# Graph network, two layers: the second engine that copies node columns, and what is rearranged around it

## The diff under test

ScalarE gets column copies as well: the eighth tile of groups 2, 4 and 6 of a turn in layer 0 and of groups 4 and 6 in layer 1. VectorE keeps two tiles a turn (groups 3 and 5, its copies now ahead of the addition of the same step). GpSimd's indirect transfers so fall from 54 to 51 in a turn of layer 0 and to 52 in one of layer 1. VectorE loads the seven window places of a turn with one register load instead of one for each group. In layer 1 the loads of the index lists are issued four groups ahead of the other loads. In the batches `x` is no longer turned by TensorE (the projection takes the turned table and the sums together, with weights stacked to 128 rows, and the bias comes from a matmul of its own), ScalarE makes all the copies out of PSUM that VectorE shared, and `x_b` is loaded one batch ahead. `AT_kept` and `picked_up` are new semaphores, and `W_sum_x` holds `W` turned twice, one half scaled by 1 + eps. The setup loads more places and keeps some of them in tiles that are used later for something else.

```diff
-VEC_PICKED = {3: (0, 0, 0, 1, 1, 1, 2, 2), 6: (2, 3, 3, 3, 4, 4, 5, 5)}
-PICKED = VEC_PICKED
+IDX_BEHIND = 4
+VEC_PICKED = ({3: (0, 0, 0, 1, 1, 1, 2, 2), 5: (2, 3, 3, 3, 4, 4, 4, 4)},
+              {3: (0, 0, 0, 1, 1, 1, 2, 2), 5: (2, 3, 3, 3, 4, 4, 4, 4)})
+ACT_PICKED = ({2: (0, 0, 0, 0, 1, 1, 1, 1), 4: (2, 2, 2, 2, 3, 3, 3, 3), 6: (4, 4, 4, 4, 5, 5, 5, 5)},
+              {4: (0, 0, 0, 1, 1, 1, 2, 2), 6: (2, 3, 3, 3, 4, 4, 5, 5)})
+PICKED = tuple({**vec, **act} for vec, act in zip(VEC_PICKED, ACT_PICKED))
...
         @block.sync
...
+            def load_idx(t, u, m):
+                sp.wait_ge(added[u], m)
+                sp.dma_start(idx[:, u, :], src_v(t, u)).then_inc(idx_in[u], 16)
...
-                        sp.wait_ge(added[u], m)
-                        sp.dma_start(idx[:, u, :], src_v(t, u)).then_inc(idx_in[u], 16)
+                        v = (u - IDX_BEHIND) % RING
+                        if u < IDX_BEHIND:
+                            load_idx(t, v, m)
+                        else:
+                            load_idx(t + 1, v, m + 1)
...
         @block.scalar
...
+            def copy_column(out, col):
+                return act.activation(out, col, ACT.Copy)
 
             def turn0(k, t, m, own):
                 for u in range(RING):
                     relu(m, u)
+                    pick_columns(act, copy_column, ACT_PICKED, 0, t, u)
 
             def batch0(s, c, m):
-                act.dma_start(x_b[:], batch_v(x, s)).then_inc(res_in, 16)
                 root(c)
...
+                load_next_batch(x, s)
                 act.wait_ge(AB_done, s + 1)
-                AB_ps, AB_rows = AB_part(0, BANK_ROWS)
-                act.activation(AB_rows, AB_ps, ACT.Copy).then_inc(AB_low_copied, 1)
+                AB_ps, AB_rows = AB_part(0, BLK)
+                act.activation(AB_rows, AB_ps, ACT.Copy).then_inc(AB_copied, 1)
...
+                for (AT_ps, first, end), done in zip(AT_parts, (AT_low_done, AT_high_done)):
+                    act.wait_ge(done, s + 1)
+                    carry_wait(act)
+                    ins = act.activation(cols_v(tables[1], s)[:, first:end, :],
+                                         AT_ps[0:D, 0:(end - first) * P].rearrange("k (c p) -> k c p", p=P), ACT.Copy)
+                ins.then_inc(AT_kept, 1)
...
             def turn1(k, t, m, own):
...
                     relu(m, u)
+                    pick_columns(act, copy_column, ACT_PICKED, 1, t, u)
...
         @block.tensor
...
             def batch0(s, c, m):
-                pe.wait_ge(res_in, s * 16 + 16)
-                carry_wait(pe)
-                for r in range(BLK):
-                    mm = pe.transpose(wide_ps[0][0:D, r * P:(r + 1) * P], x_b[:, r, :], ident[:])
-                mm.then_inc(x_turned, 1)
-                project(c, WT65)
+                project(0, c)
...
         @block.vector
...
+            def windows_of(layer, t):
+                starts = [dve.alloc_register(f"start{layer}_{u}") for u in range(RING)]
+                dve.load(starts, start_off[:, bass.ds(t, 1), 0:RING].rearrange("o t u -> o (t u)"))
...
-            def keep_sums(k, t, m, u, rows, sums):
-                start = window_start(dve, k, t, u)
+            def keep_sums(m, u, cols):
...
             def turn0(k, t, m, own):
+                cols = windows_of(0, t)
                 make_hot(t, m, 0)
                 for u in range(RING):
+                    pick_columns(dve, dve.tensor_copy, VEC_PICKED, 0, t, u)
                     dve.wait_ge(gathered[u], m * (16 * TILES))
                     dve.wait_ge(attr_up[u], m)
-                    add_up(u)
-                    pick_columns(dve, dve.tensor_copy, VEC_PICKED, 0, t, u)
+                    add_up(0, u, m)
                     if u + 1 < RING:
                         make_hot(t, m, u + 1)
                     if u >= 1:
-                        keep_sums(k, t, m, u - 1, D, sum0)
-                keep_sums(k, t, m, RING - 1, D, sum0)
+                        keep_sums(m, u - 1, cols)
+                keep_sums(m, RING - 1, cols)
 
             def batch0(s, c, m):
-                dve.wait_ge(x_turned, s + 1)
...
-                dve.wait_ge(AB_done, s + 1)
-                AB_ps, AB_rows = AB_part(BANK_ROWS, BLK)
-                dve.tensor_copy(AB_rows, AB_ps).then_inc(AB_high_copied, 1)
-                dve.wait_ge(AT_done, s + 1)
-                carry_wait(dve)
-                dve.tensor_copy(cols_v(tables[1], s), wide_ps[1][0:D, 0:BATCH].rearrange("k (c p) -> k c p", p=P))
```

More of the change, by code:

```diff
@@ L33 @@
 LN_EPS = 1e-5
-ZERO_COLS = 790
+ZERO_COLS = 395
 STEPS = 5
 CHUNK = 16
-VEC_PICKED = {3: (0, 0, 0, 1, 1, 1, 2, 2), 6: (2, 3, 3, 3, 4, 4, 5, 5)}
-PICKED = VEC_PICKED
[L40 to L43, removed]
+IDX_BEHIND = 4
[4 more added lines that the diff above has]
+PICKED = tuple({**vec, **act} for vec, act in zip(VEC_PICKED, ACT_PICKED))
+SLOTS = {u: i for i, u in enumerate(sorted({*PICKED[0], *PICKED[1]}))}
+PICKS = len(SLOTS)
+assert all(v < u and len(steps) * CHUNK == P for picks in PICKED for u, steps in picks.items() for v in steps)
+assert set(PICKED[1]) <= set(PICKED[0]) and WIN + PICKS <= P and PICKS <= BLK and COLS >= TURNS * P
 assert HALF <= P and N < N_PAD and COLS % ZERO_COLS == 0 and TURNS < 2 ** STEPS and BATCHES <= WIN
@@ L80, in build @@
         zeros = sb("zeros", [P, ZERO_COLS])
-        W_in = sb("W_in", [D, D])
-        WT65 = sb("WT65", [D + 1, D])
+        W_in = sb("W_in", [D, 2, D])
+        W_sum_x = sb("W_sum_x", [2 * D, D])
+        b_in = sb("b_in", [1, BLK, D])
         W1AB = sb("W1AB", [D + 1, 2 * D])
         W2_65 = sb("W2_65", [D + 1, D])
-        eps_in = sb("eps_in", [D, 1])
-        one_eps = sb("one_eps", [D, 1])
+        eps_in = sb("eps_in", [2 * D, 1])
+        one_eps = sb("one_eps", [2 * D, 1])
         ln_eps = sb("ln_eps", [P, 1])
@@ L148, in build @@
         AB_b = sb("AB_b", [P, 2, BLK, D])
+        diag = y[0:HALF].rearrange("p c d -> p (c d)")[:, 0:4 * HALF].rearrange("p (n h) -> p n h", h=HALF)
+        pick_src = AB_b[0:TURNS].rearrange("t a r d -> t (a r d)")[:, 0:PICKS * P].rearrange(
+            "t (i e) -> t i e", e=P).bitcast(I32)
+        pick_bytes = x1T[0:TURNS, 0:PICKS, :].bitcast(I32)
         sum_ps = [ps(f"sum_ps{w}", 512) for w in range(2)]
@@ L212, in build @@
         AB_done = sem("AB_done")
-        AB_low_copied = sem("AB_low_copied")
-        AB_high_copied = sem("AB_high_copied")
-        AT_done = sem("AT_done")
+        AB_copied = sem("AB_copied")
+        AT_low_done = sem("AT_low_done")
+        AT_high_done = sem("AT_high_done")
+        AT_kept = sem("AT_kept")
         def edges(t, u):
@@ L236, in dst_cols, with tiles_gathered @@
             return hotT[0:WIN, u % 2].bitcast(I32)
-        def tiles_gathered(u):
-            return TILES - 1 if u in PICKED else TILES
+        def tiles_gathered(layer, u):
+            return TILES - 1 if u in PICKED[layer] else TILES
         def batch_v(dram, s):
@@ L267, in pick_columns @@
         def pick_columns(eng, copy, picked_here, layer, t, step):
-            for u, steps in picked_here.items():
+            for u, steps in picked_here[layer].items():
                 for c, at in enumerate(steps):
@@ L274, in pick_columns @@
                     places = [eng.alloc_register(f"place{layer}_{u}_{e}") for e in edges_of]
-                    eng.load(places, pick_off[:, bass.ds(t * P + (SLOTS[u] * TURNS * P + c * CHUNK), CHUNK)])
+                    eng.load(places, pick_off[SLOTS[u]:SLOTS[u] + 1, bass.ds(t * P + c * CHUNK, CHUNK)])
                     cols = [tables[layer].bitcast(U8)[
@@ L286, in build @@
         ALL_STORED = 16 * (1 + 3 * BATCHES)
-        start_regs = {eng.engine: eng.alloc_register("window_start") for eng in (nc.sync, nc.vector)}
+        start_regs = {nc.sync.engine: nc.sync.alloc_register("window_start")}
         def carry_wait(eng):
@@ L344, in _ @@
                 carry_wait(sp)
-            for u in range(RING):
-                sp.wait_ge(added[u], n_pass * TURNS + 1)
-            carry_wait(sp)
+            def load_idx(t, u, m):
+                sp.wait_ge(added[u], m)
+                sp.dma_start(idx[:, u, :], src_v(t, u)).then_inc(idx_in[u], 16)
+            for v in range(RING - IDX_BEHIND):
+                load_idx(0, v, n_pass * TURNS + 1)
             with sp.Fori(0, n_pass) as k:
@@ L391, in gather_group, with gather_pass @@
                     ).then_inc(gathered[u], 16 if j + 1 < tiles else 16 * (TILES + 1 - tiles))
-            def gather_pass(table, k):
+            def gather_pass(layer, k):
+                table = A_dram if layer else x
                 with pool.Fori(0, TURNS - 1) as t:
                     for u in range(RING):
-                        gather_group(table, turn_no(pool, k, t), u, tiles_gathered(u))
+                        gather_group(table, turn_no(pool, k, t), u, tiles_gathered(layer, u))
                 m = turn_no(pool, k, TURNS - 1)
```

(96 more changed lines are left out.)

75 lines of the change are left out of this document (40 added, 35 removed).

## The program it belongs to

```python
# layer 0
msg = relu(x[src] + edge_attr)                               # 200000 x 64
agg = segment_sum(msg, dst)
x   = layernorm(x + relu(((1 + eps) * x + agg) @ W.T + b))
# layer 1
m   = relu(concatenate([x[src], x[dst], e]) @ W1 + b1) @ W2 + b2
x   = layernorm(x + segment_sum(m, dst))
```

## Where the time went without the edit

| | |
|---|---|
| time, median of 3 | 3879.11 us (3878.89 to 3879.5) |
| profiled execution | 3874.11 us, span 3872.1 us |
| POOL busy | 2848.9 us, 74%, 3024 instructions |
| PE busy | 2287.6 us, 59% |
| DVE busy | 1894.5 us, 49%, 16369 instructions |
| ACT busy | 831.9 us, 21%, 942 instructions |
| chain that ended last | POOL 52%, issue 23%, DVE 8%, PE 5% |

### Its profile

How to read it: one execution, slowest core, us unless ns; L and a number is a source line. 1 busy time by engine, 2 the same in 40 slices (tenths; PEclk the granted TensorE clock), 3 DMA queues, 4 the chain that set the end, 5 groups by cost and what they waited for, 6 DMA issues and landing times.

```text
span 3872.1 us, 60343 instructions
## 1 busy us (share of the span) xinstructions
PE 2287.6 (59%) x10985; PEld 1901.0 (49%) x10986; DVE 1894.5 (49%) x16369; ACT 831.9 (21%) x942; POOL 2848.9 (74%) x3024
## 2 busy tenths in 40 slices
PE   3555565565555565555566656755765665666566
PEld 2333343343333343334365655655755665666565
DVE  6444545454455545455444444544544444444454
ACT  2101011111111011111132322323332332332332
POOL 7777777777777777777477777777777777777775
PEclk7665666666666666666655655555555555555565
DMA  4222222222222222222122222222322232222222
GB/s 117 59 60 58 60 64 61 59 62 64 61 62 59 61 64 60 61 61 64 41 71 71 80 66 73 74 69 71 79 71 75 69 82 70 72 77 65 74 81 56
DMA packets 239045, 261.64 MB, mean 68 GB/s; under 512 B 135121, under 2 KB 145985, under 8 KB 238665
## 3 DMA queue, kind: packets, MB, share of 16 engines
q1 hardware_dynamic: 128968, 135.74, 11.8%
q0 software_dynamic: 96512, 99.02, 11.7%
q10 hardware_dynamic: 13250, 24.27, 2.1%
HBM read 245.87 MB, written 12.90 MB: 67 GB/s over the span
## 4 chain that ended last, share of the span: by engine, by line
POOL 52%; issue 23%; DVE 8%; PE 5%; DVEq 5%; DMA 3%; ACT 2%; POOLq 0%; ACTq 0%; SPq 0%
POOL gat L388 52%; DVE turned L282 5%; DVEq L275 2%; PE z_ps L616 2%; PE z_ps L543 1%; DMA gat<-A_dram,idx 1%; DVEq L280 1%; PE sum_ps L536 1%; DMA idx<-in_src 1%; DVE x_b L750 1%; DVE hT L835 1%; ACT L489 1%; ACT attr L489 1%; ACT attr L492 1%; DVEq L260 1%
## 5 line engine op out<-in xcount | busy, mean ns | idle before, releaser
L388 POOL DMA_INDIRECT gat<-A_dram,idx x1508 | 1422.9, 944 | 534.3 <-issue 484.6
L388 POOL DMA_INDIRECT gat<-in_x,idx x1508 | 1425.1, 945 | 465.2 <-issue 459.3
L536 PE MATMUL sum_ps<-hot,msg 128*64 128x96 f32 (+1 forms) x6272 | 1058.5, 359 | 1067.5 <-ACT msg L452 1060.8
L536 PEld LDWEIGHTS sum_ps<-hot,msg 128*64 128x64 f32 (+1 forms) x6272 | 950.2, 219 | 1254.0 <-ACT msg L452 1245.4
L282 DVE COPY turned<-nodes 64x1 f32 x14336 | 971.2, 149 | 871.3 <-issue 867.4
L616 PE MATMUL z_ps<-B_win,attr 97*128 97x64 f32 x3136 | 635.5, 390 | 191.7 <-ACT attr L492 190.5
L616 PEld LDWEIGHTS z_ps<-B_win,attr 97*128 97x128 f32 x3136 | 619.1, 303 | 208.9 <-issue 196.6
L452 ACT ACTIVATE msg<-gat 128x512 f32<-128x512 f32 x392 | 246.6, 629 | 2192.2 <-DVE gat L757 1411.8
L708 DVE TENSOR_TENSOR hot<-dst_rel,wide_ps 128x768 f32<-128x768 f32 x392 | 370.9, 952 | 206.3 <-issue 199.9
L757 DVE TENSOR_TENSOR gat<-z_ps,gat 128x512 f32<-128x512 f32 x392 | 259.8, 663 | 279.8 <-DMA gat<-A_dram,idx 135.0
L553 PE MATMUL z_ps<-attr,ident 128*128 128x512 f32 (+1 forms) x392 | 322.5, 931 | 19.8 <-issue 19.2
(11 more groups left out here) (80 smaller groups left out, 694.5 us busy)
## 6 DMA issues: line engine op xcount, KB each, us to landing
attr<-in_dst_row SPq DMA_DIRECT2D x196, 384.0 KB
attr<-in_ea SPq DMA_DIRECT2D x196, 256.0 KB, 2.7
gat<-in_x,idx POOLq DMA_INDIRECT x1508
gat<-A_dram,idx POOLq DMA_INDIRECT x1508
idx<-in_src SPq DMA_DIRECT2D x392, 4.0 KB
B_win<-B_dram SPq DMA_DIRECT2D x196, 24.0 KB
nodes<-in_xT ACTq DMA_DIRECT2D x1, 3136.0 KB, 20.6
x_b<-in_x ACTq DMA_DIRECT2D x14, 224.0 KB, 2.8
```

Of the source, the lines that this page charges most:

```text
L388: pool.indirect_dma_start(out=gat[:, u, j * D:(j + 1) * D], out_offset=None, in_=table[:, :], in_offset=bass.IndirectOffsetOnAxis(ap=idx[: ...
L536: mm = pe.matmul(sum_ps[u % 2][0:rows, 0:WIN], msg[:, u, j, 0:rows], hot[:, u, j, :], start=(j == 0), stop=(j == TILES - 1))
```

## A guess before measuring

GpSimd bounded the kernel before; ScalarE was expected to after, with 50 + 4 + 17 + 6 + 7, some 80 us a layer 0 turn against 64: layer 0 300 us longer, layer 1 as before, 4150 us expected, range 3650 to 4550 us.

## Timing with the edit

The kernel now needs 13.5% more time.

The kernel after takes 4399.18 us (median of 4 runs, 4394.1 to 4404.23) against 3879.0 us before. The ratio is 1.1345, 95% interval 1.1329 to 1.1361. The profiled execution has a span of 4395.5 us, 523 us more than before.

A forecast was written before the change was run, and what follows sets the result against it.

The forecast's parts named there:

- GpSimd is relieved but no longer the bound: GpSimd's indirect transfers: 84 fewer in layer 0, 56 in layer 1, worth 105 + 70 us; about 3660 us if still the bound.
- The price of a copy on ScalarE: ScalarE's column copies: VectorE's 2.08 us for a chunk of 16, place loads included, taken as a lower bound.
- The turn of layer 0: ScalarE's time in a layer 0 turn: some 80 us against 64 of GpSimd, making layer 0 300 us longer.
- 17 at the turn's end: Layer 0: ScalarE's first relu waits 10 us, plus a 1.3 us table load and 6 us of VectorE's first three chunks.
- 6 of waits for tiles just copied: Layer 0: ScalarE's three own tiles each make its next relu wait for a matmul and addition, some 2 us apiece.
- 7 of batches: Layer 0: a batch every second turn holds ScalarE some 15 us, entered as 7 us a turn.
- Layer 1: ScalarE in layer 1: 16 chunks and one-hot columns 54 us, with turn's end and batches about 68 us, as before.
- The way to the other side: ScalarE loads places while copies run, a chunk costs 1.5 us, GpSimd stays the bound: 3660 us; faster given 0.32.
- The earlier index loads: Index lists loaded earlier for GpSimd: worth up to 50 us more, beside the saved transfers.

## Review

### Why the prediction was right, and where its sum went wrong

The direction and the mechanism were right, and 4399 us lies in the range of 3650 to 4550 us. The likeliest time of 4150 us was 249 us too low, because its terms were added up too low and layer 1 was put at no loss. The main cause of the measured outcome: ScalarE's column copies, put in series with everything that its relus release, made ScalarE's turn longer than GpSimd's. With these copies alone taken out, the kernel took 3835 us and not 4399 us.

**GpSimd is relieved but no longer the bound: right.** 140 transfers fewer at 1.25 us were to save 175 us, and the earlier loads of the index lists up to 50 us more (a time of 3654 us, written as "about 3660"). The transfers did go, but in layer 0 GpSimd then waited 420 us for buffers that relu gives back, and 265 us in both layers for index lists, which are loaded only when a group has been added.

**The price of a copy on ScalarE: nearly right.** The prediction took VectorE's 2.08 us for 16 copies as a lower bound; measured are 1.95 us, so it was no lower bound, but close. ScalarE's copies are slower than VectorE's (1.57 us for 16, not 1.10 us), but its places are partly loaded while copies run: such a load takes 1.20 us at the head of a turn, and of it only 0.38 us are left between chunks, against 0.98 us on VectorE. The group of these copies in the kernel after (count | busy, mean ns of one | idle before):

```profile
L496 ACT ACTIVATE turned<-nodes 64x1 f32 x17920 | 1767.3, 186 | 455.1 <-issue 451.7
```

So one copy takes 186 ns, and as 16 take 1.57 us, they start some 92 ns apart ((1.57 - 0.19)/15). The Trainium skill, page "ScalarE: Activation LUTs", section "What ACT_TABLE_LOAD costs", gives 186 ns and 0.833 ns per column for an activation with immediate operands, and an overlap of about 93 ns back to back, by estimate 94 ns a copy; the trace agrees with both.

**The turn of layer 0: each term was near, the addition was not.** The terms were 50 us of copies, 4 of relus, 17 at the turn's end, 6 of waits for tiles just copied and 7 of batches. That is 84 us, but it was written as "some 80", and 13 us over GpSimd's old pace of 67 us, 28 times, would have been 364 us, but it was written as 300; and 300 us more than 3879 us would be 4179 us, but 4150 us was written. Added up as they stand, the terms give 17 us a turn, 476 us and 4355 us, which would have come near by luck, with layer 0 too dear and layer 1 at no loss. Measured in a turn without a batch, from one first relu to the next: 24 x 1.95 = 46.8 us of copies, 4.4 us of relus, 17.7 + 1.3 us at the turn's end, and 3 x 1.67 = 5.0 us of waits, which is 75.2 us, and the trace has 75.3 us. With a batch, in half of the turns, it is 87.6 us, so a batch adds 6 us on the mean and the mean turn is 81.5 us. Layer 0 became 400 us longer.

**Layer 1: this term was too small.** It was put at 68 us a turn and no loss: 54 us of copies, relus and one-hot columns, and 14 us for the turn's end and the batches. In the trace a turn without a batch is already 68 to 69 us, with 19.7 us from its last relu to the first of the next turn, and one with a batch 77 to 80 us, a mean of some 73 us. The turn's end alone used up the 14 us, and nothing was left for the batches. The layer became 123 us longer. With one tile on ScalarE instead of two (and two in layer 0) GpSimd set the pace in layer 1 again, and the layer took 1881.6 us instead of 2066.2 us.

**The way to the other side was half true, and would not have been enough.** It said that the places load while copies still run, so that a chunk costs 1.5 us, and that GpSimd then stays the bound at 3660 us. They do load partly beside them. But with fixed columns and no loads at all, where a chunk is its 1.57 us of copies, the kernel took 3998.5 us. Three tiles in layer 0 are too many for ScalarE's place in the chain at either price.

**The series, not the sum of work, is what costs.** ScalarE was busy 59% of the span of the slower kernel. With its copies ahead of the relu of the same step instead of behind it, the same work took 4151 us, 248 us less. With VectorE's copies put behind its addition again it took 4314 us: the wait at a turn's end got some 6 us shorter in both layers where no batch stood in it, and part came back as waits for later additions. With two tiles in layer 0 instead of three the kernel was 425 us faster, of which GpSimd's own saving could not be the cause, since it then had 28 transfers more.

**The earlier index loads: right, but smaller.** Up to 50 us were given for them. They remove the 48 us of waits, and with GpSimd as the bound their undoing cost some 36 us. What they are worth in the kernel after, where GpSimd isn't the bound, no run shows.

### What to carry to other kernels

Work that is moved from a bound engine to one that looks idle (21% busy here) is priced in the loop that the receiving engine closes: its own time in a round, plus every wait in which it stands still for others, against the time of a round at the bound. Here 64 us of GpSimd stood against 75 to 88 us, and one tile less in each layer brought GpSimd back as the bound: two tiles in layer 0 and one in layer 1 gave 3792 us, and 3781 us with the copies of layer 0 ahead of the relu that other engines wait for. Add up exactly the terms that you write down, and take a mean over rounds with and without the rare stage.

### What the runs showed of the hardware that was not expected

- A chunk of 16 copies with loaded places costs almost the same on both engines, 1.95 us on ScalarE and 2.08 us on VectorE, though the copies alone take 1.57 and 1.10 us: the slower engine hides more of the loads. The Trainium skill, page "Advanced Engine Details and Errata", section "Engine Queue Depths", gives ScalarE and VectorE a queue of 8 instructions each, which would let loads run beside copies that wait; no run here shows the depth.
- The end of a turn costs 6.4 us on VectorE, between the last sums and the next one-hot matrix, with nothing busy, in the kernel after and, by the same sum over the run (304 us against 296 us), without ScalarE's copies. The chain of waits of the kernel after splits it into register loads and a stretch without a cause (behind the dots, loads of 16 places on VectorE and on ScalarE):

```profile
1000.61 0.54 DVEq L333
1001.18 0.22 DVEq L333
1001.60 0.31 DVEq L334
1001.95 0.19 DVEq L334
1002.23 0.27 DVEq L337
1002.89 2.73 issue
1005.73 1.06 DVEq L780
...
1007.25 1.33 DVEq L294
...
1015.22 1.20 ACTq L294
```

  The load of the seven window places at once (L780) takes 1.06 us of it. The 2.73 us follow the branch. The Trainium skill, page "Runtime: NRT & Kernel Launch", section "Instruction fetch mechanics", says that a taken branch out of the instructions at hand waits for a fetch. The trace doesn't contradict it: the queue that brings instructions starts packets of 8 KB at 1002.7 and 1003.8 us, and at least one in every stretch of this kind on VectorE in the kernel after (28 of them, 2.7 to 3.6 us). To which engine the packets go it doesn't show, so it stays open.
